# Three message-passing layers and a mixing layer on a graph: the first node phase gets its own banks, double buffers and an earlier start

### What does this kernel compute?

```python
msgs = edge_weight[:, None] * x[src]                       # layer 0
x = _layernorm(x + segment_sum(msgs, dst, 6250))
# layer 1, attention over edges
h = _layernorm(x, ln_g, ln_b)
xl, xr = h @ W_l + b_l, h @ W_r + b_r                      # rows for sources, for destinations
x = _layernorm(x + (x + relu(gat(xl[src], xr[dst]) + bias)))
# layer 2, an MLP over edges; layer 3, the mean over neighbours, three gated branches
agg = segment_sum(relu(relu(concat(x[src], x[dst], edge_attr) @ W1 + b1) @ W2 + b2), dst, 6250)
x = _layernorm(x + LN(x + relu(agg @ Wn + bn)))
x = _layernorm(x + mix(x, segment_sum(x[src], dst, 6250) / deg))
```

### What does the change do?

It has six parts.

1. In the first node phase each step has banks of its own: flipped windows 0 and 1, flipped states 2 and 3, sums 4 and 5, projections 6 and 7. The projection (`project_pairs`) has two banks in place of four and goes in four parts of two blocks; a part waits until ScalarE has read the bank that it takes.
2. States are kept in `y7` and `x7` in turn, result rows in `out7` and `out_2` in turn. The scatter takes its ranks from `node_xr` itself; the copy to `xidx` is gone in this phase.
3. The sums of a batch are selected two batches ahead, the windows flipped three ahead. On ScalarE the norm of the next batch now stands ahead of this batch's result copies.
4. The first block windows of all three node phases are copied by VectorE (`first_windows`) in place of SP's transfers, and local ranks have semaphores of their own: the first two batches' are loaded ahead of the windows, in the later phases before the sweep.
5. The tables begin three steps earlier, at step 20, and the histogram's leads grow by three quads.
6. The last batch's projection goes by halves, the scattered half first.

```diff
-HIST_LEAD, COUNT_LEAD = 7, 5
+HIST_LEAD, COUNT_LEAD = 10, 8
...
+        out_2 = work[:, 0:BT * 2 * D].rearrange("p (b f) -> p b f", f=2 * D)
...
-        STEP_WEIGHTS, STEP_TABLES = 2, 23
+        STEP_WEIGHTS, STEP_TABLES = 2, 20
...
+        def outs(b):
+            return (out7, out_2)[b % 2]
...
+            def load_node_ranks(at):
+                b = at % NBAT
+                if at >= 2:
+                    sp.wait_ge(sel_ready, at - 1)
+                sp.dma_start(nlr[:, at % 2, :],
+                             bcast(nlr_d[b * BT:(b + 1) * BT, :].rearrange("j n -> (j n)"), P)).then_inc(nlr_in[at % 2], 16)
...
-                if b == 0:
+                if b == 1:
...
-                sp.dma_start(nlr[:, at % 2, :],
-                             bcast(nlr_d[b * BT:(b + 1) * BT, :].rearrange("j n -> (j n)"), P)).then_inc(block_in[at % 2], 16)
-            for b in range(NBAT):
+                if b >= 2:
+                    load_node_ranks(at)
+            load_node_ranks(0)
+            load_node_ranks(1)
+            for b in range(1, NBAT):
...
+            for s in range(2):
+                sp.wait_ge(first_scattered[s], 16 * BT * batches_of(s))
+                sp.wait_ge(first_stored[s], 16 * batches_of(s))
...
+            load_node_ranks(NBAT)
+            load_node_ranks(NBAT + 1)
...
-            for b in range(NBAT):
+            load_node_ranks(2 * NBAT)
+            load_node_ranks(2 * NBAT + 1)
+            load_degrees(1)
+            for b in range(1, NBAT):
...
+                    if l == 0:
+                        rank, of = node_xr[:, b * BT + r:b * BT + r + 1], outs(b)
+                    else:
+                        rank, of = xidx[:, r:r + 1], out7
+                    pool.indirect_dma_start(to, bass.IndirectOffsetOnAxis(rank.bitcast(U32), 0),
+                                            of[:, r, D:2 * D], None).then_inc(first_scattered[b % 2] if l == 0 else rank_scattered, 16)
...
+            def block_window(at, r):
+                if at % NBAT == 0:
+                    if r in (0, 4):
+                        pe.wait_ge(first_blocks, 2 * (at // NBAT) + r // 4 + 1)
+                elif r == 0:
+                    pe.wait_ge(block_in[at % 2], blocks_loaded(at))
+                return wins[:, at % 2, r, :]
...
+            def project_pairs(b):
+                last_batch = b == NBAT - 1
+                for k in range(4):
+                    to = bank[6 + k % 2]
+                    if 4 * b + k >= 2:
+                        pe.wait_ge(pair_read, 4 * b + k - 1)
+                    if last_batch:
+                        f0 = D * (1 - k // 2)
+                        for r in range(4 * (k % 2), min(4 * (k % 2) + 4, BT)):
+                            at = to[:, r % 4 * D:(r % 4 + 1) * D]
+                            mm(at, ht7[:, r, :], w_lr[:, f0:f0 + D], stop=False)
+                            last = mm(at, ones_b[:], b_lr_parts[:, f0:f0 + D], start=False)
+                    else:
+                        for r in range(2 * k, min(2 * k + 2, BT)):
+                            at = to[:, r % 2 * 2 * D:(r % 2 + 1) * 2 * D]
+                            mm(at, ht7[:, r, :], w_lr[:], stop=False)
+                            last = mm(at, ones_b[:], b_lr_parts, start=False)
+                    last.then_inc(pair_done if k < 3 else z_done, 1)
...
             flip_windows(0)
-            select_sums(0)
+            select_sums(0, 4)
             flip_windows(1)
+            select_sums(1, 4)
+            flip_windows(2)
             for b in range(NBAT):
-                if b + 1 < NBAT:
-                    select_sums(b + 1)
                 pe.wait_ge(norm_ready, b + 1)
-                if b + 1 < NBAT:
-                    pe.wait_ge(rows_copied, b + 2)
                 pe.wait_ge(xt_copied, b + 1)
-                to_columns(h7, D, 0).then_inc(xt_done, 1)
+                to_columns(h7, D, 2).then_inc(xt_done, 1)
                 if b + 2 < NBAT:
-                    flip_windows(b + 2)
+                    select_sums(b + 2, 4)
+                if b + 3 < NBAT:
+                    flip_windows(b + 3)
                 pe.wait_ge(xt_copied, b + 2)
-                pe.wait_ge(node_out, b + 1)
-                project(b, 4, w_lr[:], b_lr_parts)
+                project_pairs(b)
...
-            def store_xl(b):
-                act.wait_ge(node_out, b + 2)
-                act.dma_start(xl_d[b * BT * P:(b + 1) * BT * P, :].rearrange("(j k) f -> k j f", k=P),
-                              out7[:, :, 0:D]).then_inc(rows_stored, 16)
-            copy_rows(0)
-            copy_rows(1)
-            for b in range(NBAT):
+            def first_std(b):
                 act.wait_ge(var_ready, b + 1)
                 nc.scalar.activation(std[:], var[:], ACT.Sqrt).then_inc(std_ready, 1)
-                if b >= 1:
-                    rows_out(b - 1, 4, b - 1)
-                    store_xl(b - 1)
-                apply_norm(y7, h7, 1, b, norm_ready, (xt_done, b + 1))
-                columns_out(b).then_inc(xt_copied, 1)
-                if b + 2 < NBAT:
-                    copy_rows(b + 2)
-            rows_out(NBAT - 1, 4, NBAT - 1)
-            store_xl(NBAT - 1)
+            def first_norm(b):
+                apply_norm((y7, x7)[b % 2], h7, 1, b, norm_ready, (xt_done, b + 1))
+            def first_rows_out(b):
+                last_batch, to = b == NBAT - 1, outs(b)
+                if b >= 2:
+                    act.wait_ge(first_stored[b % 2], 16 * (b // 2))
+                    act.wait_ge(first_scattered[b % 2], 16 * BT * (b // 2))
+                for k in range(4):
+                    if k < 3:
+                        act.wait_ge(pair_done, 3 * b + k + 1)
+                    else:
+                        act.wait_ge(z_done, b + 2)
+                    if last_batch:
+                        f0, r0, w, c = D * (1 - k // 2), 4 * (k % 2), D, 4 - k % 2
+                    else:
+                        f0, r0, w, c = 0, 2 * k, 2 * D, 2 if k < 3 else 1
+                    nc.scalar.copy(to[:, r0:r0 + c, f0:f0 + w],
+                                   bank[6 + k % 2][:, 0:c * w].rearrange("p (r f) -> p r f", f=w)).then_inc(pair_read, 1)
+                    if k == (1 if last_batch else 3):
+                        act.wait_ge(pair_read, 4 * b + k + 1)
+                        act.sem_inc(node_out, 1)
+                act.wait_ge(pair_read, 4 * b + 4)
+                act.dma_start(xl_d[b * BT * P:(b + 1) * BT * P, :].rearrange("(j k) f -> k j f", k=P),
+                              to[:, :, 0:D]).then_inc(first_stored[b % 2], 16)
+            for at in range(3):
+                copy_rows(at)
+            first_std(0)
+            first_norm(0)
+            for b in range(NBAT):
+                if b + 1 < NBAT:
+                    first_std(b + 1)
+                columns_out(b, 2).then_inc(xt_copied, 1)
+                if b + 1 < NBAT:
+                    first_norm(b + 1)
+                if b + 3 < NBAT:
+                    copy_rows(b + 3)
+                first_rows_out(b)
...
+            def first_windows(layer):
+                first = loaded_values(mybir.EngineType.DVE, block_rank, 0, BT, NPAD)
+                at = NBAT * layer
+                dve.drain()
+                for r in range(BT):
+                    last = v.tensor_copy(wins[:, at % 2, r, :], acc[:, bass.ds(first[r], P)])
+                    if r in (3, BT - 1):
+                        last.then_inc(first_blocks, 1)
...
+            first_windows(0)
             select(0)
+            select(1)
             for b in range(NBAT):
+                y = (y7, x7)[b % 2]
                 dve.wait_ge(sums_done, b + 2)
+                if b >= 2:
+                    dve.wait_ge(norm_ready, b - 1)
...
+                if b + 2 < NBAT:
+                    select(b + 2)
...
-                if b + 1 < NBAT:
-                    select(b + 1)
...
+            first_windows(1)
...
+            first_windows(2)
```

More of the change, by code:

```diff
@@ L257, in gnn_program @@
         tables_kept, lrow_in = sem("tables_kept"), sem("lrow_in")
-        block_in, rdr_in = [sem(f"block_in{s}") for s in range(2)], sem("rdr_in")
+        block_in, nlr_in = ([sem(f"{n}{s}") for s in range(2)] for n in ("block_in", "nlr_in"))
+        rdr_in, first_blocks = sem("rdr_in"), sem("first_blocks")
+        pair_done, pair_read = sem("pair_done"), sem("pair_read")
         sel_ready, flips_done, rows_copied, sums_done, sums_read = (
@@ L284, in gnn_program @@
         rows_stored, rank_scattered = sem("rows_stored"), sem("rank_scattered")
+        first_stored, first_scattered = ([sem(f"{n}{s}") for s in range(2)] for n in ("first_stored", "first_scattered"))
         state_kept, state_stored = sem("state_kept"), sem("state_stored")
@@ L339, in loaded_values, with blocks_loaded, nlr_loaded, batches_of @@
             return values
+        def blocks_loaded(at):
```

(29 more changed lines are left out.)

45 lines of the change are left out of this document (18 added, 27 removed).

### What does the profiler show before the change?

The page is one execution under the profiler, slowest core; times in us unless marked ns, Lnnn a source line. Parts: engine busy times, 40 slices in busy tenths (PEclk is TensorE's granted clock), DMA queues, the critical chain, the costliest instruction groups (busy, mean ns, idle before and its releaser), DMA issues.

```text
span 4708.8 us, 79614 instructions
## 1 busy us (share of the span) xinstructions
PE 3314.7 (70%) x19067; PEld 2739.1 (58%) x19068; DVE 2580.1 (55%) x6455; ACT 838.3 (18%) x2562; POOL 3301.5 (70%) x3346
## 2 busy tenths in 40 slices
PE   5666666655888888897358989999945655666654
PEld 4444444444778787886258888888833443444443
DVE  7655555643777777776455555555563333323238
ACT  0000000013333333332111111111141000100015
POOL 7777777745777777775677777777717777777742
PEclk9999999996888888887679999999965555555567
DMA  4252211123776777674255666666522121121122
GB/s 105 58 161 53 53 53 53 51 66 103 186 186 181 191 182 190 181 186 122 59 140 152 156 151 156 154 154 154 126 69 54 52 52 52 51 53 52 52 57 60
DMA packets 603733, 514.04 MB, mean 109 GB/s; under 512 B 100255, under 2 KB 535246, under 8 KB 603615
## 3 DMA queue, kind: packets, MB, share of 16 engines
q0 software_dynamic: 105728, 217.12, 18.6%
q10 hardware_dynamic: 204320, 151.42, 12.0%
q1 hardware_dynamic: 293566, 144.21, 11.6%
HBM read 411.48 MB, written 91.26 MB: 107 GB/s over the span
## 4 chain that ended last, share of the span: by engine, by line
POOL 48%; issue 17%; PE 5%; DVE 4%; DMA 2%; ACT 1%; DVEq 1%; POOLq 1%; SPq 0%; ACTq 0%
POOL g L508 23%; POOL nodes L508 15%; POOL work L508 7%; PE bank L604 4%; POOL b_by_rank L550 1%; PE bank L609 1%; POOL acc L541 1%; ACT nodes L1013 1%; DVE bst L1360 1%; DMA nodes<-a_src,srcq 0%; POOLq L505 0%; ACT out L994 0%; DVE work L1828 0%; DVE z_mix L1822 0%; DVE z_mix L1817 0%
## 5 line engine op out<-in xcount | busy, mean ns | idle before, releaser
L1310 DVE TENSOR_TENSOR acc<-bank,acc 128x512 f32 x588 | 407.0, 692 | 1078.9 <-PE bank L604 1037.4
L604 PE MATMUL bank<-quads,work 128*128 128x128 f32 x3920 | 839.5, 324 | 154.2 <-DMA work<-x,srcq 149.9
L604 PEld LDWEIGHTS bank<-quads,work 128*128 128x128 f32 x3920 | 709.7, 236 | 205.0 <-issue 205.0
L604 PE MATMUL bank<-quads,g 128*128 128x128 f32 x1568 | 401.4, 437 | 434.9 <-DMA g<-x,srcq 273.8
L604 PEld LDWEIGHTS bank<-quads,g 128*128 128x128 f32 x1568 | 345.0, 324 | 530.1 <-issue 530.1
L508 POOL DMA_INDIRECT g<-x,srcq x392 | 381.2, 972 | 173.1 <-issue 117.7
L956 ACT COPY srcq<-srct 128x4 int32 (+1 forms) x784 | 149.7, 191 | 1969.3 <-PE bank L604 1828.7
L508 POOL DMA_INDIRECT g<-xl,srcq x392 | 401.3, 1024 | 119.6 <-issue 118.4
L508 POOL DMA_INDIRECT nodes<-xl,srcq x392 | 395.4, 1009 | 119.6 <-issue 119.6
L508 POOL DMA_INDIRECT nodes<-a_src,srcq x392 | 382.6, 976 | 119.6 <-issue 117.4
L508 POOL DMA_INDIRECT g<-in_x,srcq x392 | 377.6, 963 | 125.9 <-issue 118.6
(11 more groups left out here) (336 smaller groups left out, 6552.8 us busy)
## 6 DMA issues: line engine op xcount, KB each, us to landing
partial<-acc ACTq DMA_DIRECT2D x196, 288.0 KB
work<-local_rank ACTq DMA_DIRECT2D x392, 128.0 KB
work<-xr_by_rank SPq DMA_DIRECT2D x784, 64.0 KB
work<-b_by_rank SPq DMA_DIRECT2D x784, 64.0 KB
work<-in_rel_t ACTq DMA_DIRECT2D x196, 128.0 KB
g<-acc SPq DMA_DIRECT2D x147, 64.0 KB, 1.8
g<-in_x,srcq POOLq DMA_INDIRECT x392
nodes<-in_x,srcq POOLq DMA_INDIRECT x392
```

The costliest lines, as they stand in the source:

```text
L604: return nc.tensor.matmul(to, lhsT, rhs, start=start, stop=stop, skip_group_check=True)
L1310: v.tensor_tensor(window, partial_bank(l, q)[:, :], window, ALU.add).then_inc(partial_copied, 1)
```

### What were the times without the change?

| | us |
|---|---|
| median of 3 runs | 4694.13 |
| lowest and highest | 4679.52, 4702.73 |
| the profiled execution: its time, its span | 4711.65, 4708.8 |
| first gather of sweep 0 | 11.04 |
| last sum of sweep 0 ends (VectorE) | 1010.95 |
| first gather of sweep 1 | 1149.94 |
| last sum of sweep 2 ends (VectorE) | 3419.85 |
| last sum of sweep 3 ends (TensorE, VectorE) | 4532.16, 4532.98 |
| busy over the span: TensorE, VectorE, ScalarE, GpSimd | 3314.7, 2580.1, 838.3, 3301.5 |

### What was expected?

A chain of waits, no full engine, was taken to bound the node phase, and GpSimd's gathers the sweeps. 37 + 5.5 + 8.7 = 51 us less gave 4643 us against the median 4694.13; range 45 to 57 less, 4625 to 4661.

### Did it help?

Run time went down by 1.1%.

The changed kernel takes 4645.73 us, median of 4 runs (4628.77 to 4654.44), beside 4695.35 for the kernel before on the same chip (4 runs, 4679.52 to 4702.73): ratio 0.9894, 95% interval 0.9855 to 0.9934, 49.6 us less. A later set of runs has 4637.94 (4624.30 to 4640.93) beside 4693.29 (4689.90 to 4697.97): ratio 0.9883, interval 0.9866 to 0.9899, 55.4 us less. The forecast was 4643, from 51 us less.

A forecast was written before the change was run, and what follows sets the result against it.

The forecast's parts named there:

- The bound: First node phase: a single-file chain of waits sets the time before; afterwards GpSimd's scatters are the longest, 9.2 us a batch.
- Start of the first phase: Early tables and VectorE's copies of batch 0's blocks let TensorE start 9.8 us earlier (8.7 to 10.5).
- Prologue: First node phase: three batches flipped ahead of the first root, so first results come only 3.5 us earlier.
- Steady batch: First node phase: ScalarE and GpSimd each 9.2 us a batch, scatters without pause; first gather of sweep 1 37 us earlier.
- Second phase: Second node phase: early ranks and VectorE's block copies start TensorE's first product sooner, 5.5 us less (4.5 to 6.5).
- Third phase: Third node phase: GpSimd's equality starts with the last sum and its 8.02 us gap moves along, 8.7 us less (0 to 9).
- rival B: Third node phase: GpSimd's 8.02 us gap ends at its own time, so 43 us less in all, 4652; chance 12%.
- A: First node phase: TensorE stays at its low clock, only 16 us less, 4678; half low 39 us, 4656; chance 17%.
- C: First node phase: VectorE slows every scatter, at 1.52 us each, so 28 us less, 4667; chance 4%.
- D: First node phase: with two banks TensorE and ScalarE run in turn, 21.8 us a batch, slower at 4727; chance 3%.
- E: Sweep 1 takes back the first phase's gain because TensorE or windows limit it, only 14 us less, 4680; chance 3%.
- terms at nothing: Histogram's longer lead (about 3 us of VectorE, covered by queued gathers) and the last batch's split into halves gain or cost nothing.

The follow-up runs named there:

- four edits: Changed kernel with third batch's rows behind first norm, batch 0's projection before sums, third phase's copies before last gate, semaphore for GpSimd's drain: 4638.19 us, ratio 0.9878.

### Why was the prediction right, step by step?

**The bound.** Right: a chain before, GpSimd's scatters after. That GpSimd limits the phase is shown by leaving scatters out (10 us less), and that it takes the second buffer by taking it away (36 more). ScalarE is close behind, 8.56 us a batch beside GpSimd's 9.1.

**Start of the first phase.** First flip 1.8 us after the last sum, foretold 2.3. Seven addresses took the 1.0 us assumed, a copy 128x128 0.15 and not 0.27. The split of the start between tables and copies, which I left open, is 5.6 and 5.9 us of the phase.

**Prologue.** The forecast was that the batches flipped ahead eat most of the earlier start, 6.3 of 9.8 us. That was too much: the first flip came 10.2 us earlier and the first scatter 5.4 (34.5 us after the last sum, 39.9 before), so 4.8 were eaten, and only 3.0 to 3.4 in four other executions of this code, where the first scatter comes at 32.7 to 33.1. The differences of the profiled execution are: norm 0 at 18.7 and not 20.9, by 0.5 at the start, 1.0 in the flips, copies and sums (14.1 and not 15.1), 0.2 at the root and 0.5 in VectorE's scale. The rows show too what the three batches ahead cost: the variance was ready at 1018.46, the root's table load stands behind the third copy, which ends at 1022.62. Without that copy ahead of the root the first scatter came at 31.5, so it is worth 1.2 us or more.

**Steady batch.** ScalarE's 9.2 measured 8.56: of the two waits of 0.9 there is one, 0.96 in the batch from 1051.28. GpSimd's 9.2 measured 9.1, since a scatter is 0.97 as a rule and only one of the 49 is long beside a select, at 1.15 and not 1.31. Two readings of the kernel before were off without harm: GpSimd's rest was 5.2 to 7.2 us a batch and not 4 to 6, and TensorE's busy time at the full clock comes to 7.6 us a batch by the clock at which it worked (29.3 us at 2.4 GHz and half of 47.8), not 8.3 by the mean clock of the window. From first scatter to first gather 63.7 us, foretold 65.3. Of the 3.8 us by which the phase beat the forecast of 37, about half is the prologue and half this.

**Second phase.** 5.5 foretold, 5.3 in the profiled pair; the medians differ by 6.6 (116.3 and 117.4 before, 110.2 after).

**Third phase.** 8.7 foretold; from the last sum to the end 9.7 less by medians (175.8 and 176.3 before; eight executions with the changed code there, 162.8 to 170.1, median 166.4), 5.9 in the profiled pair. The reading that the gap moves with the instruction was right, and rival B is refuted. Of what fills it I had only a guess, and the rule I put beside it doesn't fit: the Trainium skill's "GPSIMD Engine Reference", section 2.1 "Instruction dispatch", charges a first call, but the execution's first product had no gap and the drain's removal took the 8.02 us away. I also let both paths end at once (4544.9 and 4545.0); the experiments show that this was so, and why neither gave a gain by itself.

**Rivals.** A: the clock is 0.57 in the first 23 us and 1.00 in the middle, so it didn't come. C: two of the 49 scatters are longer than 1.04 us, one at 1.15 beside a select and one at 1.58 beside the chain tables; no general slowing. D and E: no batch and no sweep lost time.

**The sum.** 43.4 (139.8, the mean of two executions before, less 96.4) + 6.6 + 9.7 = 59.7 us by the phases' medians, beside 49.6 and 55.4 in the medians of whole runs, whose intervals are about 31 to 68 and 47 to 63 us. Sweep 0 alone varies by 14 us between executions (its last sum ends between 1003.8 and 1018.0), which hides a difference of this size. By the medians each of the three terms lies above its own range (33 to 41, 4.5 to 6.5, 0 to 9), and their sum above 45 to 57. So the mechanism and the order of the terms held, but that the whole came within 1.4 us of 51 is partly luck. Of the terms at nothing, the histogram's longer lead can't be told from the spread: sweep 0 takes 992.8 and 989.0 us from first to last gather before, and 985.7 to 999.9 in the eleven executions with the longer lead.

### What carries over to other kernels?

When a chain is taken apart, look for the engine that is full next, and price the batch by it: here the issue of scatters, 1.27 us each, set the phase whatever ScalarE and TensorE gained. Two waits that end at the same time must be shortened together; either alone shows next to nothing, and in the trace only the later one is named. Moving a small step forward on one in-order engine pays only as far as the waits that stand ahead of its user on the next engine.

### What did the runs show of the hardware?

The first drain on GpSimd behind the gathers holds the next instruction for 8.02 us in the twelve executions that have it there, to 0.01; the next one for 0.15. A semaphore between the same two instructions costs under 0.1. The time then comes up at the next drain, the one with which the program ends: it takes 10.05 us in the run without the drain and 10.04 in the one with four edits, 8.0 more than the product of 2.07 beneath it, where it takes 2.17 to 4.01 and ends with the product in the other twelve. So the 8 us belong to the first drain behind the gathers wherever it stands; at the program's end they are free, because GpSimd is through at least 62 us before the last instruction. What the drain waits for isn't shown.

A GpSimd product of two 128x896 operands holds VectorE for nearly its whole length: VectorE's 128x896 sum, started 0.17 us behind it, took 2.84 us instead of 1.09, 0.94 of them behind GpSimd's end, and a 128x7 step started 0.11 us behind another took 2.04 instead of 0.16, ending 0.03 us after GpSimd's 4489.98 and 2.12. The Trainium skill's "GPSIMD Engine Reference", section 8 "Key points", says that the two contend when VectorE uses a two-port mode or two SBUF inputs. The rows agree for the sum, which has two SBUF inputs, and show nearly a full stop rather than a slowing; the 128x7 step has one input, and which mode it runs in the trace doesn't show.
